# Query tiles of the causal attention dealt to the two column halves as 0,3,4,7 and 1,2,5,6

**Trace summary.** One profiled execution on the slowest core, in us unless ns is written; L12 is line 12 of the kernel. 1 busy time (PEld: TensorE's weight loads), 2 busy tenths in 40 slices (PEclk: granted clock), 3 DMA queues, 4 the chain that ended last, 5 costly groups with the idle time before them and its releaser, 6 DMA issues.

```text
span 2014.3 us, 34045 instructions
## 1 busy us (share of the span) xinstructions
PE 1706.3 (85%) x10724; PEld 990.9 (49%) x10724; DVE 1321.0 (66%) x3191; ACT 1111.7 (55%) x2328; POOL 334.1 (17%) x343
## 2 busy tenths in 40 slices
PE   3799999699985455988989998987499999969995
PEld 1344444477763112555555555555234444347774
DVE  5677776577775747666465665534567777467777
ACT  3377777388864343444434434333257777748883
POOL 6000000000001400444343434340600000000000
PEclk9699999799997557987667968569679999969998
DMA  4111110021202133111111201020211111011110
GB/s 135 63 53 44 46 49 17 1 86 62 83 1 90 50 88 89 49 32 49 52 40 45 59 22 53 23 68 16 104 56 45 46 47 51 1 54 63 62 53 21
DMA packets 67657, 104.28 MB, mean 52 GB/s; under 512 B 19560, under 2 KB 37424, under 8 KB 65456
## 3 DMA queue, kind: packets, MB, share of 16 engines
q1 hardware_dynamic: 57872, 84.87, 13.3%
q0 software_dynamic: 8192, 16.79, 3.1%
q10 hardware_dynamic: 1456, 0.90, 0.2%
HBM read 74.80 MB, written 8.59 MB: 41 GB/s over the span
## 4 chain that ended last, share of the span: by engine, by line
PE 68%; DVE 11%; issue 6%; ACT 5%; DVEq 3%; another core or an unknown queue 3%; SPq 2%; DMA 1%; ACTq 0%; POOL 0%; POOLq 0%
PE bank L687 10%; PE bank L833 9%; PE bank L671 7%; PE bank L646 6%; PE bank L823 6%; PE bank L987 5%; PE bank L1000 2%; PE bank L1015 2%; PE bank L1003 2%; PE bank L1031 2%; DVEq L1624 2%; ACT experts L1132 2%; PE bank L968 2%; PE bank L1034 1%
## 5 line engine op out<-in xcount | busy, mean ns | idle before, releaser
L1299 DVE TENSOR_REDUCE arena<-bank 128x1 f32<-128x512 f32 (+3 forms) x768 | 383.1, 552 | 170.2 <-PE bank L648 116.3
L1059 ACT ACTIVATE arena<-bank 128x512 f32<-128x512 f32 (+3 forms) x768 | 335.4, 493 | 144.6 <-PE bank L673 122.1
L624 POOL DMA_INDIRECT arena<-kv_rows,IDX x256 | 248.7, 971 | 483.7 <-PE bank L1034 343.1
L646 PE MATMUL bank<-arena 72*128 72x512 bf16 (+3 forms) x768 | 259.8, 346 | 39.7 <-DMA arena<-arena 37.7
L671 PE MATMUL bank<-arena 99*128 99x512 bf16 (+3 forms) x768 | 254.4, 335 | 6.1 <-ACT arena L1065 4.3
L687 PE MATMUL bank<-arena 128*32 128x512 f32 (+3 forms) x1536 | 225.8, 502 | 0.0
L572 POOL TENSOR_TENSOR rstd<-vareps,neghalf 128x8 f32<-128x8 f32 x14 | 23.5, 1678 | 1172.8 <-DVE vareps L1292 1172.8
L1357 DVE TENSOR_TENSOR experts<-arena,experts 128x512 fp32r<-128x512 f32 x256 | 171.6, 690 | 70.5 <-ACT experts L1132 70.5
L1130 ACT ACTIVATE arena<-bank,bias 128x512 f32<-128x512 f32 x256 | 185.9, 726 | 45.8 <-PE bank L823 45.8
L823 PE MATMUL bank<-experts,experts 128*128 128x512 f32 x768 | 196.8, 403 | 7.3 <-ACT experts L1132 5.2
L1132 ACT ACTIVATE experts<-bank,bias 128x512 fp32r<-128x512 f32 x256 | 187.2, 731 | 0.0
(11 more groups left out here) (249 smaller groups left out, 2533.7 us busy)
## 6 DMA issues: line engine op xcount, KB each, us to landing
arena<-wt_rows SPq DMA_DIRECT2D x16, 1024.0 KB, 4.8
arena<-q_rows SPq DMA_DIRECT2D x192, 48.0 KB
arena<-k_rows SPq DMA_DIRECT2D x192, 48.0 KB
arena<-in_L_ffn_w SPq DMA_DIRECT2D x32, 256.0 KB, 5.1
arena<-arena SPq DMA_DIRECT2D x32, 256.0 KB
XT<-idx_rows SPq DMA_DIRECT2D x16, 512.0 KB
arena<-kv_rows,IDX POOLq DMA_INDIRECT x256
arena<-HN SPq DMA_DIRECT2D x32, 128.0 KB, 2.4
```

Of the source, the lines that this page charges most:

```text
L624: pool.indirect_dma_start(G[d % GR][:, g, :], None, kv_rows, bass.IndirectOffsetOnAxis(ap=IDX[:, q, k * GB + g:k * GB + g + 1], axis=0))\
L646: m = pe.matmul(o[:, 0:hi - lo], QB[buf][s][0:ROWS, qt * P:(qt + 1) * P], KB[buf][s][0:ROWS, lo:hi], start=True, stop=True)
L1059: act.activation(PT[w % PT_RING][:, 0:m], bank[S_RING + w % S_RING][:, 0:m], ACT.Exp, scale=float(HD) ** -0.5)\
L1299: dve.tensor_reduce(rowmax[:, hf, s, qt:qt + 1], bank[u % S_RING][:, 0:n], AX_X, ALU.max).then_inc(max_done, 1)
```

**Starting point.**

| | us |
|---|---|
| median of 3 runs (lowest, highest) | 2016.75 (2015.0, 2020.17) |
| the profiled execution, its own time | 2016.14 |
| its span | 2014.3 |
| PE busy | 1706.3 (85%) |
| DVE busy | 1321.0 (66%) |
| ACT busy | 1111.7 (55%) |
| L671 second-pass scores, PE, x768 | 254.4 |
| L687 value products, PE, x1536 | 225.8 |
| L1059 exponentials, ACT, x768 | 335.4 |
| L1299 row maxima, DVE, x768 | 383.1 |

**Computes.**

```python
to_heads = lambda t: t.reshape(b, s, H, hd).transpose(0, 2, 1, 3)      # H = 16, hd = 8
q, k, v = (to_heads(q), to_heads(k), to_heads(v))
scores = jnp.einsum('bhqd,bhkd->bhqk', q, k) / jnp.sqrt(jnp.float32(hd))
causal = jnp.tril(jnp.ones((s, s), bool))
scores = jnp.where(causal, scores, jnp.finfo(scores.dtype).min)
attn = jax.nn.softmax(scores, axis=-1)
o = jnp.einsum('bhqk,bhkd->bhqd', attn, v)
o = o.transpose(0, 2, 1, 3).reshape(b, s, d) @ w_o
```

**Change tried.** The query projection writes its columns in the order 0,3,4,7,1,2,5,6 of the query tiles of each batch. The second pass takes its half `hf` from this order and skips the leading tiles that lie before the key tile, which gives 30 units instead of 24 with the same number of columns. First-pass units are spread over the second pass by columns instead of one for each unit. The score, transpose and output code looks tiles up by their place (`POS`).

```diff
--- before.py
+++ after.py
@@ -1,3 +1,4 @@
+import itertools
 from contextlib import ExitStack
 
 import numpy as np
@@ -135,9 +136,22 @@
 PT_RING = 8
 S_RING = 3
 
+ORDER = (0, 3, 4, 7, 1, 2, 5, 6)
+POS = [ORDER.index(t) for t in range(TB)]
+
+
+def skipped(kc, hf):
+
+    return sum(t < kc for t in ORDER[4 * hf:4 * hf + 4])
+
+
 UNITS1 = [(s, t, hf) for t in range(TB) for s in range(2) for hf in range(2) if hf * BANK < (t + 1) * P]
-UNITS2 = [(s, kc, hf) for kc in range(TB) for hf in range(2) for s in range(2) if (hf + 1) * BANK > kc * P]
+UNITS2 = [(s, kc, hf) for kc in range(TB) for hf in range(2) for s in range(2) if skipped(kc, hf) < 4]
 N1, N2 = len(UNITS1), len(UNITS2)
+FIRST = [w for w in range(N2) if UNITS2[w][1] == 0]
+LATER = [w for w in range(N2) if w not in FIRST] + FIRST
+DONE = [0] + list(itertools.accumulate(4 - skipped(*UNITS2[w][1:]) for w in LATER))
+AHEADS = {w: DONE[k + 1] * N1 // DONE[-1] - DONE[k] * N1 // DONE[-1] for k, w in enumerate(LATER)}
 MAX_AT = 5
 ROW_LOADS = 16 * (2 * 2 * 3 + 1)
 EARLY = N1 // 2
@@ -643,7 +657,7 @@
             pe.wait_ge(max_done, MAX0 + N1 * n + u + 1 - S_RING)
             lo, hi = hf * BANK, min((qt + 1) * P, (hf + 1) * BANK)
             o = bank[u % S_RING]
-            m = pe.matmul(o[:, 0:hi - lo], QB[buf][s][0:ROWS, qt * P:(qt + 1) * P], KB[buf][s][0:ROWS, lo:hi], start=True, stop=True)
+            m = pe.matmul(o[:, 0:hi - lo], QB[buf][s][0:ROWS, POS[qt] * P:(POS[qt] + 1) * P], KB[buf][s][0:ROWS, lo:hi], start=True, stop=True)
             if hi == (qt + 1) * P:
                 m = pe.matmul(o[:, hi - lo - P:hi - lo], ident_b[:, :], mask_qk[:, :], start=False, stop=True, skip_group_check=True)
             m.then_inc(s1_done, 1)
@@ -655,7 +669,7 @@
             pe.wait_ge(mb_ready, n + 1)
             mt = bank[7][:, :].bitcast(BF16)
             for qt in range(TB):
-                m = pe.transpose(mt[:, qt * P:(qt + 1) * P], MB[:, qt, :], ident_b[:, :])
+                m = pe.transpose(mt[:, POS[qt] * P:(POS[qt] + 1) * P], MB[:, qt, :], ident_b[:, :])
             m.then_inc(mt_done, 1)
 
         def pe_scores(pe, c, it, buf, w):
@@ -666,10 +680,10 @@
                 pe.wait_ge(maxrow_ready, 2 * n + 2)
 
             pe.wait_ge(exp_done, EXP0 + N2 * n + w + 1 - S_RING)
-            lo, hi = max(kc * P, hf * BANK), (hf + 1) * BANK
+            lo, hi = hf * BANK + skipped(kc, hf) * P, (hf + 1) * BANK
             o, rows = bank[S_RING + w % S_RING], MAXROW + MAXROWS
             m = pe.matmul(o[:, 0:hi - lo], KB[buf][s][0:rows, kc * P:(kc + 1) * P], QB[buf][s][0:rows, lo:hi], start=True, stop=True)
-            if lo == kc * P:
+            if POS[kc] // 4 == hf:
                 m = pe.matmul(o[:, 0:P], ident_b[:, :], mask_kq[:, :], start=False, stop=True, skip_group_check=True)
             m.then_inc(st_done, 1)
 
@@ -682,7 +696,7 @@
             pe.wait_ge(exp_done, EXP0 + N2 * n + units[-1] + 1)
             for w in units:
                 s, _, hf = UNITS2[w]
-                lo = max(kc * P, hf * BANK)
+                lo = hf * BANK + skipped(kc, hf) * P
                 r = (2 * s + hf) * STRIP
                 m = pe.matmul(bank[6][r:r + STRIP, lo - hf * BANK:BANK], VS[buf][:, s, kc, :],
                               PT[w % PT_RING][:, 0:(hf + 1) * BANK - lo], start=(kc == 0), stop=True, skip_group_check=True)
@@ -712,7 +726,7 @@
             for kc in range(1, TB + 1):
                 for w in [w for w in range(N2) if UNITS2[w][1] == kc]:
                     pe_scores(pe, c, it, buf, w)
-                    ahead(1)
+                    ahead(AHEADS[w])
                 if kc == MAX_AT and left >= 1:
                     pe_maxrows(pe, c, it + 1)
                 pe_values(pe, c, it, buf, kc - 1)
@@ -723,19 +737,25 @@
         def pe_first_scores(pe, c, it, buf, ahead):
             for w in [w for w in range(N2) if UNITS2[w][1] == 0]:
                 pe_scores(pe, c, it, buf, w)
-                ahead(1)
+                ahead(AHEADS[w])
+
+        def turned_queries(blk):
+
+            tiles = XT[:, blk // 2 * L:(blk // 2 + 1) * L].rearrange("p (i r k) -> p i r k", i=2, k=P)
+            return tiles[:, :, 1:3, :] if blk % 2 else tiles[:, :, 0:4:3, :]
 
         def pe_ffn(pe, c):
             n_turn = (0, 4)[c]
             pe_turn(pe, lambda t: XN[:, t, :], n_turn, xn_ready, NG * 2 * c)
 
             for n in range(8):
-                if n % 2 == 0:
-                    pe.wait_ge(xt_ready, NG * n_turn + n // 2 + 1)
+                if n % 4 == 0:
+                    pe.wait_ge(xt_ready, NG * n_turn + n // 2 + 2)
                 if n >= 4:
                     pe.wait_ge(r1_done, 8 * c + n - 3)
                 pe.matmul(bank[4 + n % 4][:, :], w_qkv[:, (n % 2) * D:(n % 2 + 1) * D],
-                          XT[:, (n // 2) * BANK:(n // 2 + 1) * BANK], start=True, stop=True).then_inc(qk_done, 1)
+                          turned_queries(n // 2) if n % 2 == 0 else XT[:, (n // 2) * BANK:(n // 2 + 1) * BANK],
+                          start=True, stop=True).then_inc(qk_done, 1)
             for g in range(NG):
                 for t in range(4):
                     m = pe.matmul(bank[g][:, t * P:(t + 1) * P], XT[:, (4 * g + t) * P:(4 * g + t + 1) * P],
@@ -750,7 +770,7 @@
             todo = list(range(EARLY))
 
             def ahead(n):
-                for _ in range(n * EARLY // 4):
+                for _ in range(EARLY // len(FIRST)):
                     pe_pass1(pe, c, 1, 1, todo.pop(0), 0)
 
             pe_first_scores(pe, c, 0, 0, ahead)
@@ -759,7 +779,7 @@
             pe.wait_ge(att_done, ATT0 + PAIRS * (c + 1))
             for gq in range(NG):
                 for t in range(4):
-                    m = pe.transpose(bank[gq][:, t * P:(t + 1) * P], ATT[:, 4 * gq + t, :], ident)
+                    m = pe.transpose(bank[gq][:, t * P:(t + 1) * P], ATT[:, 4 * gq // TB * TB + POS[(4 * gq + t) % TB], :], ident)
                 m.then_inc(turned, 1)
             for gq in range(NG):
                 pe.wait_ge(xt_ready, NG * (n_turn + 1) + gq + 1)
@@ -1055,7 +1075,7 @@
 
                 k = UNITS2[w - PT_RING][1]
                 act.wait_ge(pv_done, PV0 + TB * n + k + 1 - (TB if w < PT_RING else 0))
-                m = (hf + 1) * BANK - max(kc * P, hf * BANK)
+                m = BANK - skipped(kc, hf) * P
                 act.activation(PT[w % PT_RING][:, 0:m], bank[S_RING + w % S_RING][:, 0:m], ACT.Exp, scale=float(HD) ** -0.5)\
                    .then_inc(exp_done, 1)
```

**Estimate beforehand.** TensorE was taken to bound the attention stages; value products free 41 us, but waits take most back, leaving about +0.05 us a pass, 2 us in all: 2019 us, range 1990 to 2038.

**Outcome.** The kernel now needs 2.8% more time.

The changed kernel takes 2073.22 us (median; 2063.86 to 2079.5) beside 2015.87 us for the kernel before: a ratio of 1.0282, 95% interval 1.0254 to 1.031. It is 57 us slower.

A forecast was written before the change was run, and what follows sets the result against it.

The forecast's parts named there:

- +0.15, +0.25 and -0.4 us: Per pass: longer stretch from key tile 4's values to next first scores, first-pass units moved elsewhere, saving on key tiles 2 and 3.
- TensorE sets the pace: In the attention stages TensorE is busy 99.41 of 100 us at full clock; a pass takes 18.2 us.
- The value products save 1.3 us a step: Value products: widest strips add up to 20 tiles instead of 26, freeing 1.3 us a pass, 41 us in all.
- Some 1.5 us stand idle behind the copy: Key tile 6: TensorE's fourth score waits for the first exponential, behind ScalarE's 2.05 us row-maxima copy; some 1.5 us idle.
- forecast to grow from 4.3 to 4.45 us: Stretch from key tile 4's values to the next pass's first scores: 4.3 us before, 4.45 us expected after.
- Two first-pass units fewer inside, which cost some 0.25 us elsewhere net: Two first-pass units leave the stretch from key tile 4's values to the next first scores, costing some 0.25 us elsewhere.

**Why the prediction was wrong.**

The forecast was 2019 us, 1990 to 2038, with a sum of about zero in each step (a pass of the loop, two heads; its terms, +0.15, +0.25 and -0.4 us, add up to 0.00, where it says 0.05). Measured were 2073 us and +1.53 us a step, 18.11 to 19.64.

**The main cause.** The change cost 2.50 us a step in waits of TensorE, of two origins, and gave back 0.97. One cost, 1.25 us, is the dealing of the first-pass units by columns: it moved two of these units (scores of a following step, whose row maxima VectorE takes) from key tile 7 into the first scores of the next step. With the first-pass units dealt by key tile as before, and nothing else changed back, the kernel took 2035.34 us instead of 2073.22. The other, 1.26 us, is ScalarE's copy of the row maxima, which now stands ahead of four short second-pass units instead of two long ones. With that copy shortened alone (8 columns instead of 1024) the kernel took 2022.23 us. With both, it took 1985.82 us, faster than the kernel before with the same short copy (2010.88 us), and a step took 17.14 us.

**TensorE sets the pace.** Right. Every difference of a step's length could be read from TensorE's own timeline.

**The value products save 1.3 us a step.** Right for the products themselves: from each group's start to TensorE's next instruction they add up to 6.53 us in a step before and to 5.27 us in the changed kernel with both waits out of the way, 1.26 us less. The step itself got 0.97 us shorter there, as smaller waits took the rest. The largest of them stands before the fourth score of key tile 4, in that kernel's timeline (PEld is TensorE's weight load):

```profile
124.63 0.10 PEld L689 LDWEIGHTS bank<-arena 99*128 99x128 bf16 x1 [0.21 <-ACT arena L1083]
```

The changed kernel has the same wait of 0.21 us. So of the 0.4 us that key tiles 2 and 3 were to save only 0.13 show (from the values of key tile 0 to those of key tile 4, 9.60 us instead of 9.73).

**Some 1.5 us stand idle behind the copy.** Right as a mechanism, nearly so in size: the trace shows 1.32 us before the fourth score of key tile 6. But the whole stretch from the values of key tile 4 to the next first scores, forecast to grow from 4.3 to 4.45 us, grew from 4.32 to 4.76 us (3.85 + 0.91), 0.3 us more than that: the value products of key tiles 6 and 7 at its end now wait too (next point).

**"Two first-pass units fewer inside, which cost some 0.25 us elsewhere net".** This is the step that failed. The forecast gives no working for the 0.25, and VectorE, which reads these units, does not appear in it. The stretch that took the units in, the first scores, grew by 1.17 us, from 1.67 to 2.84: the two additional units make six row maxima in a row on VectorE, 2.88 us against 1.72, behind three banks, and TensorE waits about 0.6 us. Where the units were taken away there is a second cost: at key tile 7 they had filled the time in which TensorE waits for the last exponentials. The value products of key tiles 6 and 7, 0.63 us in the changed kernel with the units dealt by key tile, take 0.98 us without them. The dealing by key tile put back made a step 1.25 us shorter; 0.22 of that is one unit of key tile 6, which then stands ahead of the fourth score and not behind it. In the kernel before, with its 24 second-pass units and old order, the dealing by columns alone cost 0.71 us a step (2030.88 us).

The 1.53 us are thus +1.17 in the first scores, +0.44 from the values of key tile 4 to the next first scores, -0.13 from key tile 0 to key tile 4 and +0.05 in what is left.

**What was not in the forecast.** From the first output transposes to the last, the two attentions together are 56.6 us longer in the profiled executions. The steps explain about 40 us of it: 28 of them at 1.32 (behind the first loop) to 1.53. The rest comes at a few places. At the first loop return of the first attention ScalarE stands idle for 3.98 us, ended by nothing that the profile shows, where the kernel before has no such entry (idle time of ScalarE, 90 to 400 us, after: for whom, us in total, times, longest):

```profile
ACT arena L1079 <- PE bank L687: 46.8, 51, 2.4
...
ACT arena L1079 <- issue: 4.0, 1, 4.0
```

All kernels with 30 units have an entry of 3.0 to 4.0 us there, neither of the two experiments with 24 units has one. In the second attention only the two kernels with 30 units dealt by key tile have one, of 2.7 and 2.6 us. The Trainium skill, "Runtime: NRT & Kernel Launch", section "Instruction fetch mechanics", says that a taken branch to a target outside the part of the program at hand makes the engine wait for a fetch; the trace agrees as to place, and no run varied the program's length by itself. So the cause of this stop stays open.

Then TensorE's clock. Before, it was granted in full through all steps; now it falls to half (1.2 of 2.4 GHz), behind that stop and also where there is no stop (windows of 2 us: length, busy time and instructions of PE, PEld, DVE, ACT, POOL, granted clock, DMA share, GB/s):

```profile
242.00:244.00 2.00, 1.86 (x28) 0.85 (x28) 0.56 (x1) 0.94 (x5) 0.00 (x0) 0.99 0.00 0
244.00:246.00 2.00, 2.00 (x11) 0.83 (x8) 0.36 (x1) 1.20 (x2) 0.00 (x0) 0.50 0.00 0
```

The step in which it fell, from 243.28, took 21.89 us instead of 19.64. Ahead of it stands the 1.32 us wait of an ordinary step. The Trainium skill, "TensorE: Matmul & The Clock Gate", section "A second HAM failure mode: psum-queue depth-cycling", tells of a kernel whose small repeated pauses between groups make the clock fall and rise; the trace agrees in part: with both waits gone the clock stayed full from the second step to the last but one in each attention. But with only one of them gone it also fell nowhere there except behind the stop and, with the copy's wait left, once near the end of each attention. Which pauses it takes stays open.

**What to carry to other kernels.**

Work that is dealt out as filler has two prices: what it costs the engine that issues it, and whether its reader on another engine can take it at that place. Count, for each stretch, what every engine has to do there, the reader included, and look where the filler is taken away: it may have been what hid a wait. A fixed block on an in-order engine (here a 2 us copy) was hidden only by work that the ring of banks let pass; splitting the units behind it into more and shorter ones shortened that work, and TensorE waited 1.32 us where it had not waited before.

**What the runs showed of the hardware.**

Strips of value products run side by side and cost their widest, from a group's start to TensorE's next instruction: in the kernel after 0.57 us for four strips of two query tiles (133.91 to 134.48), and 0.57 us as well for two strips of two tiles beside two of one (136.86 to 137.43); in the kernel before 0.77 us for two strips of three and 0.98 us for two of four. The granted clock fell to 0.50 for about 7 us behind a step in which TensorE had waited no longer than 1.32 us at once.
